# Softplus through PSUM and a new order of the work around a selective scan, in an eight-core decoder block

### What is the reference?

```python
# 1: selective scan over ctx_1024, gated by the normalised x
u  = silu(conv(in_proj(ctx)) + conv_b)                 # 256 channels, 256 steps
dt = softplus(dt_proj(x_proj_dt(u)) + dt_proj_b)
A  = -exp(A_log)                                       # 256 x 16 states
state = state * exp(dt * A) + (dt * u) * B             # for each step, 16 states n
y  = sum_n(state * C) + D * u
x  = x + tanh(g_xattn[0]) * y * silu(layernorm(x))
# 2: feed-forward, weights rounded to float8_e4m3fn
x  = x + tanh(g_ffn[0]) * down(silu(gate(layernorm(x))) * up(layernorm(x)))
# 3: cross attention, 16 heads of 16; q and k layer-normed by head
q  = LN(layernorm(x) @ Wq + bq); k = LN(ctx @ Wk + bk); v = ctx @ Wv + bv
x  = x + tanh(g_xattn[1]) * (attn(q, k, v) @ Wo + bo)
# 4: 8 experts, the best 2, and a shared one: not touched
```

### What was edited?

The softplus keeps ln(1 + t), t = exp(-|x|), for large t, and takes a cubic in t for small t. Before, VectorE computed a four-term series in SBUF; after, ScalarE squares (into PSUM), VectorE does one step, and GpSimd makes the mask. |x| moves from ScalarE to VectorE.

```diff
-                def series(e, first, last):
...
-                            v.tensor_scalar(q, t, -0.25, 1.0 / 3.0, ALU.mult, ALU.add).then_inc(done, 1)
...
-                            v.tensor_scalar(sp_m[:, e, :], t, 1.0 / 32.0, None, ALU.is_lt).then_inc(done, 1)
...
-                            v.scalar_tensor_tensor(q, q, b, t, ALU.add, ALU.mult).then_inc(done, 1)
+                    v.tensor_scalar(sp_x[:, e, :].bitcast(U32), ps[:, DTP[e], 0:L].bitcast(U32), 0x7FFFFFFF, None, ALU.bitwise_and).then_inc(sem["sp_abs"], 1)
+                    g.tensor_scalar(sp_m[:, e, :], sp_x[:, e, :], SMALL, None, ALU.is_gt).then_inc(sem["sp_mask"], 1)
+                    a.activation(ps[:, UP[e], L:2 * L], sp[:, 2, e, :], ACT.Square, scale=CUB_SCALE, bias=vec[:, V_CUB:V_CUB + 1]).then_inc(sem["sp_sq"], 1)
+                    v.scalar_tensor_tensor(q, q, CUB_REST, sp[:, 2, e, :], ALU.add, ALU.mult).then_inc(sem["sp_cub"], 1)
```

```diff
-DIAG = tuple(range(0, NS, 2))
+DIAG_G = (2, 3, 4, 5), (6, 7, 8, 9), (11, 12, 13, 14)
+DIAG = (0,) + DIAG_G[0] + DIAG_G[1] + DIAG_G[2]
...
+            def scaled(n):
+                a.wait_ge(sem["duT"], 2)
+                for t in range(T2):
+                    a.activation(scaled_du(n)[:, t, :], duT[:, t, :], ACT.Copy, scale=bt[:, t, n:n + 1]).then_inc(sem["scaled_a"], 1)
```

```diff
+                pe.wait_ge(sem["zero"], 1)
+                keep_up(7, 6, D)
...
                         if k == NS - 1:
+                            pe.wait_ge(sem["ksq"], 1)
+                            pe.wait_ge(sem["q_out_v"], 2)
+                            pe.matmul(ps[:, KC, :], cBD, flat(ksq), start=True, stop=True).then_inc(sem["kvar"], 1)
+
+                            loaded(pe, "xo")
+                            pe.wait_ge(sem["h"], NS - 1)
+                            for c in range(K2):
+                                pe.matmul(ps[:, X1C[c], 0:P], cA, xT[:, c, :], start=True, stop=False)
...
-                pe.wait_ge(sem["vst"], 2)
```

```diff
-V_PIECES = 2, 3, 7, 8
+V_PIECES = 2, 3, 4, 5
...
+                rounded(6)
                 g.wait_ge(sem["yz"], 2)
                 loaded(g, "xo")
                 g.tensor_tensor(x1[:, :, :], xT[:, :, :], yo[:, :, :], ALU.add).then_inc(sem["x1"], 1)
+                rounded(7)
+                rounded(8)
```

More of the change, by code:

```diff
@@ L219, in later @@
             return raw_gu[:, taken[0] - n:taken[0]]
+        qsq, lnq = (later(K2 * P).rearrange("p (k c) -> p k c", k=K2) for _ in range(2))
         rec = later(SLOTS * P).rearrange("p (s c) -> p s c", s=SLOTS)
@@ L309, in _, with rounded @@
         def _(g):
+            def rounded(piece):
+                i = G_PIECES.index(piece)
+                r, m = rounding(piece)
+                g.wait_ge(sem["q_abs"], piece + 1)
+                g.tensor_scalar(m, m, MAG_MIN, None, ALU.max).then_inc(sem["q_sum"], 1)
+                g.wait_ge(sem["q_sum"], 2 * i + 1)
+                g.tensor_tensor(r, r, m, ALU.add).then_inc(sem["q_sum"], 1)
+                g.wait_ge(sem["q_sum"], 2 * i + 2)
+                g.tensor_tensor(r, r, m, ALU.subtract).then_inc(sem["q_out"], 1)
             def main():
@@ L316, in main @@
                 yield T["conv"]
[L317 to L320, removed]
+                loaded(g, "start")
+                g.tensor_scalar(halfD[:, :], vec[:, V_D:V_D + 2], 0.5, None, ALU.mult).then_inc(sem["small"], 1)
+                rounded(0)
+                g.wait_ge(sem["act_const"], 3)
+                g.tensor_scalar(negA[:, :, :], negA[:, :, :], -1.0, None, ALU.mult).then_inc(sem["small"], 1)
+                for e in range(2):
+                    g.wait_ge(sem["sp_abs"], e + 1)
+                    g.tensor_scalar(sp_m[:, e, :], sp_x[:, e, :], SMALL, None, ALU.is_gt).then_inc(sem["sp_mask"], 1)
+                yield T["softplus"]
+                diagonals(0)
+                yield T["scan"] - 1
+                rounded(1)
+                for n in range(NS - 1):
                     yield T["scan"] + T["d"] * n + 1
@@ L348, in main @@
                 g.tensor_tensor(r3[:, :], lv[:, :], mhalf[:, 0:1], ALU.pow).then_inc(sem["r3"], 1)
[L350 to L359, removed]
@@ L374, in rounded @@
[L374 to L385, removed]
@@ L387, in _, with diagonals @@
-            together(main(), diagonals(), inputs(), gate_of_z(), rounded())
+            def diagonals(i):
+                g.wait_ge(sem["bt"], 2)
+                loaded(g, "small")
+                n, d0 = DIAG_G[i], DIAG.index(DIAG_G[i][0])
+                for t in range(T2):
+                    one = ident.rearrange("p (a c) -> p a c", a=1).to_broadcast([P, 4, P])
+                    b = bt[:, t, n[0]:n[3] + 1].rearrange("p (n a) -> p n a", a=1).to_broadcast([P, 4, P])
+                    g.tensor_tensor(diag[:, t, d0:d0 + 4, :], one, b, ALU.mult).then_inc(sem["diag"], 1)
@@ new lines, in later_diagonals @@
+            def later_diagonals():
+                for i, n in ((1, 0.5), (2, 4.5)):
+                    yield T["scan"] + T["d"] * n + 1
+                    diagonals(i)
+            def gate_of_z():
+                yield T["scan"] + T["d"] * 1.5
+                g.wait_ge(sem["pool_const"], 1)
+                g.wait_ge(sem["zvar"], 1)
+                g.tensor_tensor(zr[:, :], zv[:, :], mhalf[:, :], ALU.pow).then_inc(sem["zrstd"], 1)
+                g.wait_ge(sem["zrstd"], 1)
+                g.tensor_scalar(zs[:, :], zr[:, :], -1.0, None, ALU.mult).then_inc(sem["zshift"], 1)
+                g.tensor_tensor(zn[:, :], zr[:, :], zmv[:, :, 0], ALU.mult).then_inc(sem["zshift"], 1)
+                yield T["scan"] + T["d"] * 8
+                for e in range(2):
+                    g.tensor_scalar(zh[:, e, :], xzs[:, e, L - OWN:], zmv[:, e, 0:1], zr[:, e:e + 1], ALU.subtract, ALU.mult).then_inc(sem["zhat"], 1)
+                yield T["scan"] + T["d"] * 11
+                g.wait_ge(sem["zhat"], 2)
+                g.wait_ge(sem["zsig"], 1)
+                g.tensor_tensor(zg[:, :, :], zh[:, :, :], zt[:, :, :], ALU.mult).then_inc(sem["zg"], 1)
@@ L431, in main @@
                 a.wait_ge(sem["c_ps"], 1)
                 a.activation(cstack[:, :], ps[0:CROWS, CPB, 0:OWN], ACT.Copy, scale=0.5).then_inc(sem["c_hi"], 1)
-                yield T["softplus"] + 1
-                for n in range(NS):
+                a.wait_ge(sem["bt"], 2)
+                for t in range(T2):
+                    a.activation(diag[:, t, 0, :], ident, ACT.Copy, scale=bt[:, t, 0:1]).then_inc(sem["diag0"], 1)
+                a.wait_ge(sem["small"], 2)
+                a.wait_ge(sem["zeros"], 1)
@@ L435, in main @@
+                for e in range(2):
+                    a.wait_ge(sem["dt"], e + 1)
+                    a.activation(dA[:, 0, e, 1:L], dt_sb[:, e, 1:L], ACT.Exp, scale=negA[:, e, 0:1]).then_inc(sem["dA"], 1)
+                    a.wait_ge(sem["duT_ps"], e + 1)
+                    a.activation(duT[:, :, e * P:e * P + P], ps[:, DUT, e * L:e * L + L].rearrange("p (t c) -> p t c", t=T2), ACT.Copy).then_inc(sem["duT"], 1)
+                scaled(SCALED[0])
+                for n in range(1, NS):
                     yield T["scan"] + T["d"] * n - 1
-                    if n == 0:
-                        a.wait_ge(sem["small"], 1)
-                        a.wait_ge(sem["zeros"], 1)
@@ L502, in main @@
                             a.activation(hT[:, c0:c1, :].rearrange("p m q -> p (m q)"), ps[:, HTB[i % 2], 0:(c1 - c0) * P], ACT.Copy).then_inc(sem["hT"], 1)
-            def rounded():
-                def at(n):
-                    return T["scan"] + T["d"] * n + 0.15
-                place = [T["u"] + 1, T["u"] + 1, T["softplus"] + 0.5, at(1.4), at(2.5), at(4), at(5.2), at(7.2), at(10.2)]
-                for i, (name, _) in enumerate(PIECES):
-                    r, m = rounding(i)
-                    yield place[i]
-                    loaded(a, name)
-                    if i >= MAGS:
-                        a.wait_ge(*out_of(i - MAGS))
-                    a.activation(m, r, ACT.Abs, scale=MAG).then_inc(sem["q_abs"], 1)
@@ new lines, in scale, with magnitudes @@
+            def scale(out_, in_, by):
+                a.activation(out_, in_, ACT.Copy, scale=by).then_inc(sem["scaled"], 1)
+            def scaled(n):
+                a.wait_ge(sem["duT"], 2)
+                for t in range(T2):
+                    a.activation(scaled_du(n)[:, t, :], duT[:, t, :], ACT.Copy, scale=bt[:, t, n:n + 1]).then_inc(sem["scaled_a"], 1)
+            def magnitudes():
+                def at(n):
+                    return T["scan"] + T["d"] * n - 0.9
+                for i, place in ((1, 1), (2, 5), (3, 9), (4, 13), (5, 13.5), (6, 14), (7, 14.5), (8, 15)):
+                    yield at(place)
+                    if i == 2:
+                        a.wait_ge(sem["bqr"], 1)
+                    if i == 3:
+                        a.wait_ge(sem["q_out_v"], 1)
+                    if i in (4, 5):
+                        a.wait_ge(sem["cb_sb"], 4)
+                    magnitude(i)
```

(111 more changed lines are left out.)

406 lines of the change are left out of this document (166 added, 240 removed).

### Where does the old version spend its time?

The page is one execution under the profiler, slowest core; times in us unless marked ns, Lnnn a source line. Parts: engine busy times, 40 slices in busy tenths (PEclk is TensorE's granted clock), DMA queues, the critical chain, the costliest instruction groups (busy, mean ns, idle before and its releaser), DMA issues.

```text
span 141.0 us, 1987 instructions; the slowest of 8 cores (136.9 to 141.1 us)
## 1 busy us (share of the span) xinstructions
PE 113.1 (80%) x740; PEld 88.5 (63%) x740; DVE 83.5 (59%) x161; ACT 54.7 (39%) x127; POOL 46.3 (33%) x56
## 2 busy tenths in 40 slices
PE   0699900599996973939999999899888779999992
PEld 0368600389974752925479898797676658667781
DVE  0088999956799999994001177106836452694411
ACT  3259400746786994200110375322159002341520
POOL 6005976008199998764005800300000001000000
PEclk9999965555999999595556999999999999999999
DMA  3999999998100000000000000000000000000001
GB/s 88 259 294 302 344 321 327 351 346 317 56 0 2 0 0 0 2 0 0 5 0 0 0 0 0 5 0 0 0 5 0 5 0 0 0 0 2 0 0 37
DMA packets 2765, 10.82 MB, mean 77 GB/s; under 512 B 442, under 2 KB 954, under 8 KB 2372
## 3 DMA queue, kind: packets, MB, share of 16 engines
q1 hardware_dynamic: 2324, 10.24, 22.3%
q10 hardware_dynamic: 432, 0.47, 1.1%
HBM read 10.58 MB, written 0.13 MB: 76 GB/s over the span
## 4 chain that ended last, share of the span: by engine, by line
PE 60%; DVE 20%; POOL 6%; issue 5%; ACT 4%; DMA 3%; DVEq 0%; POOLq 0%
PE ps L1091 8%; PE ps L1081 4%; PE ps L943 4%; PE ps L923 4%; PE ps L832 4%; PE ps L911 3%; DMA st_in<-in_start 3%; POOL pb L327 3%; PE ps L1023 2%; DVE sp L605 2%; DVE raw_gu L707 2%; PE ps L913 2%; PE ps L889 2%; PE ps L956 2%; DVE hb L654 2%
## 5 line engine op out<-in xcount | busy, mean ns | idle before, releaser
L444 ACT ACTIVATE dA<-dt_sb,negA 128x255 f32<-128x255 f32 x32 | 14.4, 498 | 19.9 <-DVE dt_sb L614 10.1
L654 DVE TENSOR_TENSOR_SCAN hb<-dA,ps 128x512 f32<-128x512 f32 x16 | 18.9, 1202 | 3.4 <-PE ps L911 3.4
L327 POOL TENSOR_TENSOR pb<-hb,csb 128x256 f32<-128x256 f32 x16 | 15.2, 960 | 11.7 <-DVE hb L654 11.7
L923 PE MATMUL ps<-pb,cst 128*128 128x256 f32 x32 | 12.2, 477 | 0.8 <-POOL pb L327 0.8
L1091 PE MATMUL ps<-w13s,bT 128*128 128x352 f32 x40 | 12.5, 459 | 0.0
L911 PEld LDWEIGHTS ps<-diag,duT 128*128 128x128 f32 x64 | 10.7, 243 | 1.0 <-issue 0.5
L911 PE MATMUL ps<-diag,duT 128*128 128x128 f32 x64 | 10.9, 327 | 0.0
L348 POOL TENSOR_TENSOR r<-lv,mhalf 128x1 f32<-128x1 f32 x1 | 0.6, 578 | 29.4 <-DVE lv L723 29.4
L1091 PEld LDWEIGHTS ps<-w13s,bT 128*128 128x128 f32 x40 | 7.4, 190 | 3.4
L832 PE MATMUL ps<-cst 128*128 128x256 f32 x32 | 8.7, 393 | 0.0
L881 PE MATMUL ps<-cst,du 128*128 128x128 f32 x4 | 1.4, 447 | 8.2 <-DVE du L618 8.1
(11 more groups left out here) (235 smaller groups left out, 260.7 us busy)
## 6 DMA issues: line engine op xcount, KB each, us to landing
w13s<-in_w SPq DMA_DIRECT2D x2, 1760.0 KB, 21.2
w2s<-in_w SPq DMA_DIRECT2D x1, 1792.0 KB, 27.7
raw_gu<-in_w_gu SPq DMA_DIRECT2D x3, 512.0 KB, 10.1
raw_dn<-in_w_dn SPq DMA_DIRECT2D x1, 768.0 KB, 13.2
wo<-in_w_o SPq DMA_DIRECT2D x1, 512.0 KB, 13.8
con<-in_cons SPq DMA_DIRECT2D x1, 401.0 KB, 8.7
st_in<-in_start SPq DMA_DIRECT2D x1, 287.5 KB, 4.1
xzs<-in_xz SPq DMA_DIRECT2D x1, 256.0 KB, 5.2
```

What stands on the lines that cost most here:

```text
L327: g.tensor_tensor(pb[:, n % 3], hb[:, n % 3, :, L - OWN:], c, ALU.mult).then_inc(sem["p"], 1)
L444: a.activation(dA[:, n % 3, e, 1:L], dt_sb[:, e, 1:L], ACT.Exp, scale=negA[:, e, n:n + 1]).then_inc(sem["dA"], 1)
L654: v.tensor_tensor_scan(flat(hb[:, n % 3]), flat(dA[:, n % 3]), ps[:, DBU[n % 3], :], 0.0, ALU.mult, ALU.add).then_inc(sem["h"], 1)
L923: pe.matmul(ps[:, YB, 0:D], ident, flat(pb[:, k % 3]), start=(k == 0), stop=(k == NS - 1)).then_inc(sem["yacc"], 1)
```

### What were the times without the change?

| | us |
|---|---|
| median of 3 runs | 143.26 (142.55 to 143.71) |
| profiled execution, its own time | 143.2 |
| its span, slowest core (all cores) | 141.1 (136.9 to 141.1) |
| TensorE busy | 113.1 |
| VectorE busy | 83.5 |
| ScalarE busy | 54.7 |
| GpSimd busy | 46.3 |

### What happened to the run time?

Faster: a run takes 13.2% less time than it did.

The changed kernel takes 124.28 us (median of 4, 123.08 to 124.37) against 142.91 us (median of 4, 142.29 to 143.71) for the kernel before on the same chips: 0.8675 of the time, 95% interval 0.8603 to 0.8746. It is 18.6 us faster. The traced core (core 3, the slowest) has a span of 122.6 us; the cores range from 118.9 to 122.6 us.

What follows compares the result with a forecast made beforehand. VectorE was taken to bound the kernel from the convolution to the scan's end, then TensorE at half its clock. 143.3 - 9 (front) - 5.5 (scan) - 8 (behind it) + 1.4 (feed-forward rounding) - 0.5 (query stage) = 121.7 us, range 116 to 129.

Steps and rivals of the forecast that it cites:

- The front: Ahead of the scan: without z's normalisation and most of the series, the first scan step starts near 21.5 instead of 30.63 us, 9 us gained.
- the last du at 18 us: Ahead of the scan: the last product du, made at 26.64 us before, is put at 18 us.
- VectorE steps of 0.42 us each: Ahead of the scan: each VectorE step of 256 columns takes about 0.42 us, the basis for du's time.
- about 1 us: Ahead of the scan: key and query-weight products, standing ahead of du's transposes, give back about 1 us.
- The scan: The 16 scan steps: work leaves VectorE, partly for ScalarE and GpSimd; 34.4 us become 29 us, 5.5 us gained.
- GpSimd is the next limit, near 1.8 us a step: 29 us: In the scan: GpSimd, already busy 22.26 of 26 us, was expected to limit the steps next.
- Behind the scan: Last scan step to first copy of x: values and x leave this path; 13.3 us become 5.3 us, 8 us gained.
- The feed-forward block: Rounding inside this block, on VectorE and GpSimd, gives back about 1.4 us.
- The query stage: The query stage gains about 0.5 us.
- The prediction's slower case: TensorE at 0.51 clock through the whole scan, 46 us for 16 steps, and a half-clock tail: about 146 us; chance of slower 0.02.

### Why was the prediction right in the total and wrong in the scan?

It forecast 121.7 us (116 to 129) and 124.28 us were measured. The main cause of the gain is the front: VectorE's queue ahead of the scan, emptied of z's normalisation, of the rounding's magnitudes and of the softplus series. With those three put back into the changed kernel it took 134.58 us, 10.3 of the 18.6 us. In the traced execution two of its cores also ran at a granted 0.81 late in the kernel; on the median core the span grew by 9.3 us, of the 19.0 us that the change gained there (139.2 to 120.2 us). The second cause is TensorE's queue behind the scan: with only the values' products moved, the kernel before fell from 143.87 to 136.9 us.

**The front, forecast 9 us, measured 11.0.** The step "the last du at 18 us" (du is the product of dt and u, the scan's input) met 18.45 us. Its reason, VectorE steps of 0.42 us each, held: the new step on the series reads PSUM and took 0.43 us beside GpSimd's work. Of the 8.1 us that the last du moved, the softplus series accounts for 2.3 us (it alone put back: du at 20.70 instead of 18.39 us on the median core); z's normalisation and the magnitudes account for the other 5.8 us (both also put back: 26.45 us). So the new softplus is the smaller half of this gain. In time it is worth 1.4 us by the one undisturbed execution without it (125.72 us), and 2.9 us on the median core.

The forecast's "about 1 us" for the key and query-weight products ahead of du's transposes was right: in the changed kernel the first half of du is ready 1.26 us before TensorE gets to it, on all eight cores. So the start of the scan is now set by TensorE's queue and no longer by VectorE's, where TensorE had waited 6.9 us for du before. The remaining gain beyond the forecast lies between the last du and the first scan step, 1.2 us instead of 4.0. The step now begins with half the channels, and ScalarE makes copies that VectorE made; no run separates these.

**The scan, forecast 5.5 us, measured 1.2 us on the slowest core and 3.7 us on the median core.** This is the step that failed: "GpSimd is the next limit, near 1.8 us a step: 29 us". It took 33.15 us. The forecast added up GpSimd's work and did not look at its order. Four us of rounding (one piece of the feed-forward weights) stood in its queue ahead of the first product with C; the state has three buffers, so the fourth scan step waited for that product. With that piece's rounding moved behind the early steps, the scan took 27.7 us on five of eight cores. On the slowest core the granted clock also fell to 0.50 during TensorE's wait of 2.75 us and stayed there for 10 us; its scan took 2.7 us longer than that of a core that waited as long and kept 1.00. Nor was GpSimd the limit where the queue ran freely: ten late steps took 14.7 us, from 36.92 to 51.57 us, with GpSimd busy 10.50 of 16 us and TensorE, VectorE and ScalarE each over 15 us.

The time fell by only 1.5 to 2.0 us when the rounding was moved (122.83 us, 122.3 us undisturbed), since the time is that of the slowest core and the clock of three cores fell at about 22 us all the same, without that wait. Why the clock falls on some cores and not on others is open: up to there their instructions and waits are alike to 0.2 us, apart from a shift common to all engines of a core.

**Behind the scan, forecast 8 us, measured 9.0 (7.4 on the median core).** Right in mechanism, and 1 us short in size: 4.33 us instead of 13.30. The six products of values stood at half clock in front of the last sums. Moving them alone gave 6.6 us of it on the median core, and cost 0.9 us in the query stage; the rest belongs to x's centring and to the last product with C, which no run took apart.

**The feed-forward block, forecast -1.4 us, measured -2.9.** The forecast put 1.4 us for the rounding there "on VectorE and GpSimd" and gave no working. VectorE's two operations on its piece alone are 1.37 us long. What the size lacked is what GpSimd's rounding does to VectorE: with the two pieces that GpSimd rounds there left out the block was 1.43 us shorter. Beside them VectorE's products of 128 columns took up to 1.29 us instead of 0.35 us, and those are on the path. Leaving out the piece that VectorE rounds gave back only 0.76 us, since another of these products then fell beside GpSimd. An estimate from both: 1.43 and 1.37 make 2.8 of the 2.9 us.

**The query stage, forecast 0.5 us, measured 0.3** from x2 to the end (0.2 on the median core).

**The other side.** The prediction's slower case needed half clock through the whole scan and tail. Half clock came, for 10 us of the slowest core's scan, and ended at 37.0 us. That the sum came out near is in part luck: the front and the tail came out 3 us better, the scan and the feed-forward block 6 us worse.

### What carries over to other kernels?

When work is moved off a full engine, read the order in the queue that takes it, and not only the sum: one block of 4 us ahead of the first product of a ring of three buffers stalls the whole ring (scan 30.8 us with it there, 27.7 us without). When an engine's queue has been emptied, look for who waits at the same point now: here TensorE's own products stood 1.26 us ahead of du, and a still shorter VectorE chain can't be expected to start the scan earlier. On VectorE, give an operand that a chain reads often a place in PSUM when GpSimd works beside it. Price a wait of TensorE with the clock that may fall behind it, and judge by the slowest core.

### What did the runs show of the hardware?

VectorE's operations with two inputs in SBUF (and plain scales of SBUF data) take two to four times as long beside GpSimd's tensor operations: 0.35 us against 0.63 and 1.29 us, 0.28 against 1.12 us. With one input in PSUM they kept 0.43 us beside GpSimd's diagonals. The Trainium skill, page "SBUF — State Buffer", section "Who interferes with whom", says that a VectorE instruction with two SBUF inputs contends with a GpSimd instruction that reads SBUF, and that one with at most one SBUF input, outside its two-port modes, does not. The traces agree: 128 columns with both inputs in SBUF took 1.29 us, 256 columns with one in PSUM 0.43 us.

With six filler products on zeros ahead of the first real ones, those were faster: the scan's two input projections (four records) took 1.03 us from 6.38 us on, where they took 2.08 us before (below, timeline of before, core 1, then of after, core 3), although the granted clock reads 1.00 in both stretches. They also started 1.5 us later, behind the fillers, so that the two products behind them ended only 0.5 us earlier (8.46 against 8.96 us). No run changed the fillers alone. What the granted clock does not show there stays open.

```profile
4.88 2.08 PE L853 MATMUL ps<-st_in 128*128 128x256 f32 x4 [4.88 <-DMA st_in<-in_start]
```

```profile
6.38 1.03 PE L856 MATMUL ps<-st_in 128*128 128x256 f32 x4
```

TensorE's clock fell on some cores and not on others at the same wait: 1.00 on core 2 and 0.50 on core 3 behind 2.75 us of idle time on both. Behind 8 us of idle time it fell on all eight (0.50 from 26 to 36 us, VectorE's front put back), and behind 2.06 us ahead of the scan too (0.50 from 23 to 26 us, the softplus series put back).
